# Two closing pairs interleaved, and the work around a stage change re-ordered, in a fast-matrix-product kernel

### Which function is being tuned?

```python
def L0(x):                       # F = 2752, rank 16, one adapter per sequence
    gate = x @ W_gate.T + 0.5 * (x @ A_gate[a].T) @ B_gate[a].T
    up   = x @ W_up.T   + 0.5 * (x @ A_up[a].T)   @ B_up[a].T
    act  = silu(gate) * up
    return act @ W_down.T + 0.5 * (act @ A_down[a].T) @ B_down[a].T
def L1(x, language):             # 8 experts of rank 16, two gated per token
    gates = top-2 softmax of x @ Wr.T + 5.0 * one_hot(language)
    return x @ W.T + 2.0 * sum over experts e of gates[e] * (x @ A[e].T) @ B[e].T
x = x + L0(x)
x = x + L1(x, language)
```

### What was edited?

The last two gate pairs (20 and 21) are run side by side, where before pair 21 followed behind pair 20. For this the product 5 of pair 21 goes to the free bank `ex`, and pair 19's block b12 is copied out by ScalarE (`keep_b12`) before its buffer is written again. The down operands are loaded in another order, and rounded and split at other steps. The rank-16 part of DOWN moves behind all seven products of the first two down pairs. The last activations and variants (`act1`, `make_t`) move to later steps of DOWN. A slot of the raw ring now waits for the last direct read of its weights and for the sum of product 3, and no longer for the split of product 3. In OUT, the rounding and splitting of the first operands is put at other steps, and the remainder of the gated h (`split_h`) comes ahead of `take_v`.

```diff
...
     last = PAIRS[stage] - 1
-    for p in range(3, last):
+    for p in range(3, last - (stage == GATE)):
         at += products((p, 5), (p, 6), (p + 1, 1), (p, 7)) + terms(p, 11) + products((p + 1, 2)) + terms(p, 22)
         at += products((p, 4)) + terms(p, 21) + products((p, 3)) + terms(p, 12)
+    if stage == GATE:
+        p, q = last - 1, last
+        at += products((p, 5), (q, 1), (p, 6), (q, 2), (q, 5), (p, 7)) + terms(p, 11, 22) + products((q, 6), (p, 4))
+        at += terms(p, 21) + products((q, 7), (p, 3)) + terms(p, 12) + products((q, 4)) + terms(q, 11, 22, 21)
+        return at + products((q, 3)) + terms(q, 12)
     at += products((last, 5), (last, 6), (last, 3), (last, 7)) + terms(last, 11, 22, 12)
...
             if g == 0 and duo == 0:
-                at += head(1, 2) + both(5, 6) + [("L", g, 0)] + both(7, 4, 3)
+                at += head(1, 2) + both(5, 6, 7, 4, 3) + [("L", g, 0)]
             elif g + 1 < LAST_GROUP:
...
-V_STEPS = ({1: (-7, -6), 2: (-5, -4), 5: (-1, 0), 6: (1, 2), 3: (3, 4), 7: (5, 6), 4: (7, 8)},
+V_STEPS = ({1: (-8, -7), 2: (-6, -5), 5: (-4, -3), 6: (-1, 0), 7: (1, 2), 4: (4, 5), 3: (7, 8)},
            {1: (19, 20), 2: (22, 23), 5: (24, 25), 6: (27, 28), 7: (29, 30), 4: (32, 33), 3: (35, 36)},
...
-    return max(step_no(half, stage, p, j) for j in range(1, 8)) + 1
+    return max(step_no(half, stage, p, j) for j in (1, 2, 5, 6, 7, 4)) + 1
...
         def bank_b(p):
-            return ex[:, 0, :] if p == 1 else bc[:, 0, :]
+            return ex[:, 0, :] if p in (1, PAIRS[GATE] - 1) else bc[:, 0, :]
...
             st = GATE if t < T_DOWN else DOWN if t < T_OUT else OUT
-            eng.wait_ge(w_ready, pair_split(of, st, (t - (0, T_DOWN, T_OUT)[st]) // 2))
+            p = (t - (0, T_DOWN, T_OUT)[st]) // 2
+            eng.wait_ge(w_ready, pair_split(of, st, p))
+            eng.wait_ge(sum_ready, sum_no(of, st, p, 3))
...
                 for i in range(FT // 2):
-                    for j in (1, 5, 2, 3, 7, 6, 4):
+                    for j in (1, 5, 2, 3, 7, 6, 4) if i + 1 < FT // 2 else (2, 3, 1, 5, 7, 6, 4):
                         store_variant(half, i, j)
...
                         gather_lb(1)
-                for k, js in ((7, (7, 4)), (5, (5, 6)), (6, (2, 3))):
+                for k, js in ((6, (2, 3)), (7, (7, 4)), (5, (5, 6))):
                     for j in js:
...
                 load_v(half, 0, 1)
+                load_v(half, 0, 2)
                 load_w(half, 0)
-                load_v(half, 0, 2)
+                load_v(half, 0, 5)
                 load_w(half, 1)
-                for j in (5, 6, 3):
+                for j in (6, 7, 4, 3):
                     load_v(half, 0, j)
...
                                  ).then_inc(ad_in, 16)
-                load_v(half, 0, 7)
-                load_v(half, 0, 4)
                 for g in range(LAST_GROUP):
...
                         pe.wait_ge(expert_read, 2 * half)
+                elif j == 5 and p == PAIRS[GATE] - 1:
+                    pe.wait_ge(tail_sum, CHUNKS * (half + 1))
                 elif j == 5 and g:
...
                     g = pair_no(half, GATE, PAIRS[GATE] - 1)
-                    pe.wait_ge({1: a_read, 2: c_read, 5: (b_read, d_read)[p]}[j], g + 1 if j == 5 else g + p)
+                    pe.wait_ge({1: a_read, 2: c_read, 5: (b_read, d_read)[p]}[j], g + p)
...
+            def keep_b12(half):
+
+                sc.wait_ge(act1_done, (PAIRS[GATE] - 1) * half + PAIRS[GATE] - 3)
+                sc.wait_ge(stored[7], stored_no(half, FT // 2 - 3))
+                copy(variant(7, FT // 2 - 2), buf(1, 0, 1)).then_inc(b12_kept, 1)
+                sc.wait_ge(b12_kept, half + 1)
+
             def keep(half, st, p, j):
...
                             sc.wait_ge(stored[3], stored_no(half, (p - 3) // 2))
-                        sc.wait_ge(t_made, made_no(half, (p - 3) // 2, 7 if s else 6))
+                        if p == PAIRS[GATE] - 1:
+                            keep_b12(half)
+                        sc.wait_ge(t_made, made_no(half, (p - 3) // 2, (5 if p == PAIRS[GATE] - 1 else 7) if s else 6))
                     if p >= 3 and j == 7:
...
                             round_lb(half, 0)
-                        elif j == 5 and p >= 3:
+                        elif j == 5 and 3 <= p < PAIRS[GATE] - 1:
                             round_lb(half, p)
...
                             round_lb(half, 1)
+                        if p == PAIRS[GATE] - 2:
+                            round_lb(half, p + 1)
                         sc.wait_ge(d_read, g + 1)
...
                             round_b_down(half, at // 2 - 25)
-                        if at in (4, 16, 45):
-                            round_ad(half, (4, 16, 45).index(at))
+                        if at in (9, 16, 45):
+                            round_ad(half, (9, 16, 45).index(at))
                         at -= BEGIN_LAST
...
                             minus_ldown(half)
-                        if at in (16, 17):
-                            round_x(half, OUT, 1, 2 * (at - 16))
-                            round_x(half, OUT, 1, 2 * (at - 16) + 1)
-                        if at in (20, 21):
-                            round_x(half, OUT, 5, at - 20)
-                        if at in (26, 27):
-                            round_x(half, OUT, 2, 2 * (at - 26))
-                            round_x(half, OUT, 2, 2 * (at - 26) + 1)
+                        if at in (16, 17, 18, 19):
+                            round_x(half, OUT, 1, at - 16)
+                        if at in (24, 26):
+                            round_x(half, OUT, 5, at // 2 - 12)
+                        if at == 27:
+                            round_x(half, OUT, 2, 0)
+                            round_x(half, OUT, 2, 1)
                     elif kind == "L" and p == LAST_GROUP:
...
                         ahead(half, BEFORE[OUT] + STEP[OUT][(p, j)])
+                        if (p, j) == (0, 1):
+                            round_x(half, OUT, 2, 2)
+                            round_x(half, OUT, 2, 3)
                         if (p, j) in PREPARE[OUT]:
...
                     dve.wait_ge(sum_ready, sum_no(half, st, p, 5))
+                if j == 5:
+                    behind = sums_pair(half, st, p)
+                    if behind:
+                        dve.wait_ge(w_ready, step_no(*behind, 3) + 1)
                 {5: lambda: add(s, a21, a22), 6: lambda: less(s, s, a11),
                  7: lambda: less(a21, a11, a21), 3: lambda: less(s, a12, s)}[j]().then_inc(sum_ready, 1)
+
+            def sums_pair(half, st, p):
+
+                if p >= 2:
+                    return half, st, p - 2
+                if st == GATE:
+                    return (half - 1, OUT, PAIRS[OUT] - 1 - p) if half else None
+                return half, st - 1, PAIRS[st - 1] - 2 + p
...
                             take_v(half, GATE, p)
-                            if p > 2 and p % 2:
+                            if 2 < p < PAIRS[GATE] - 1 and p % 2:
                                 make_t(half, (p - 3) // 2, 6)
...
                             ahead(half, STEP[GATE][(p, j)])
-                        if j == 5 and p > 2:
+                        if j == 5 and 2 < p < PAIRS[GATE] - 1:
                             act1(half, p - 1)
                             make_t(half, (p - 2) // 2 if p % 2 == 0 else (p - 3) // 2, 7 if p % 2 else 5)
-                        if j == 6 and p > 2 and p % 2:
+                        if j == 6 and 2 < p < PAIRS[GATE] - 1 and p % 2:
                             make_t(half, (p - 3) // 2, 4)
...
                             tail_product(half)
-                        elif j == 5 and p >= 3:
+                        elif j == 5 and 3 <= p < PAIRS[GATE] - 1:
                             split_lb(half, p)
...
                         take_d(half, GATE, p, xr[:, 6, CH:NT] if p == 0 else None)
+                        if p == PAIRS[GATE] - 2:
+                            split_lb(half, p + 1)
                         if p == 1:
...
                         ahead(half, BEFORE[DOWN] + at)
-                        if at == 3:
+                        if at == 1:
+                            act1(half, PAIRS[GATE] - 2)
+                            make_t(half, FT // 2 - 2, 7)
+                        if at in (2, 3):
+                            make_t(half, FT // 2 - 2, 6 if at == 2 else 4)
+                        if at == 9:
                             nc.vector.memset(ranks[:, :, P:P + P // 2].bitcast(F32), 0.0)
                             nc.vector.memset(ranks[:, :, 5 * P // 2:7 * P // 2].bitcast(F32), 0.0)
-                        if at == 6:
                             nc.vector.memset(ldown, 0.0).then_inc(ldown_cleared, 1)
-                        if at in (6, 17, 46):
-                            split_ad(half, (6, 17, 46).index(at))
-                        if at == 7:
-                            act1(half, PAIRS[GATE] - 1)
```

(39 more changed lines are left out.)

### Where does the old version spend its time?

The page is one execution under the profiler, slowest core; times in us unless marked ns, Lnnn a source line. Parts: engine busy times, 40 slices in busy tenths (PEclk is TensorE's granted clock), DMA queues, the critical chain, the costliest instruction groups (busy, mean ns, idle before and its releaser), DMA issues.

```text
span 1653.7 us, 19727 instructions
## 1 busy us (share of the span) xinstructions
PE 1596.6 (97%) x6904; PEld 1305.4 (79%) x6904; DVE 1167.4 (71%) x1810; ACT 666.5 (40%) x1094; POOL 143.9 (9%) x234
## 2 busy tenths in 40 slices
PE   6999999999999999989999999999999999999999
PEld 5788888888877888777877888888888778877777
DVE  7776666666695868787596666666667869687864
ACT  5543333333452424344355433333334425243532
POOL 4011000010001000000200001101100100000011
PEclk9999999999999999999999999999999999999999
DMA  5235333333454534223723343333335544433154
GB/s 195 69 118 217 114 106 105 106 105 112 156 202 154 202 89 153 90 90 134 157 64 104 106 168 106 110 113 107 110 112 189 186 164 151 128 113 119 65 139 73
DMA packets 99780, 210.99 MB, mean 128 GB/s; under 512 B 9794, under 2 KB 42818, under 8 KB 99682
## 3 DMA queue, kind: packets, MB, share of 16 engines
q1 hardware_dynamic: 79104, 147.48, 27.0%
q0 software_dynamic: 20576, 62.25, 11.9%
q10 hardware_dynamic: 2, 0.00, 0.0%
HBM read 152.54 MB, written 60.03 MB: 129 GB/s over the span
## 4 chain that ended last, share of the span: by engine, by line
PE 80%; DVE 12%; issue 3%; ACT 2%; DMA 2%; SPq 1%; DVEq 0%; ACTq 0%
PE chain L903 32%; PE cd L903 12%; PE bc L903 11%; PE chain L855 11%; PE bc L855 4%; PE cd L855 4%; DVE xv_lo L1326 3%; PE ex L873 3%; DVE wv_lo L1326 2%; DVE xr L1332 2%; DVE xr L1329 1%; DMA stage<-w_down 1%; PE bc L917 1%; DVE xb L1329 1%; PE cd L917 1%
## 5 line engine op out<-in xcount | busy, mean ns | idle before, releaser
L903 PE MATMUL chain<-xv_hi,wv_hi 128*128 128x512 f32 x864 | 342.8, 397 | 26.6 <-ACT xb L1005 13.5
L1326 DVE TENSOR_TENSOR wv_lo<-stage,wv_hi 128x512 fp32r<-128x512 f32 (+1 forms) x312 | 210.0, 675 | 224.1 <-ACT wv_hi L1005 223.8
L903 PE MATMUL chain<-xv_lo,wv_hi 128*128 128x512 f32 x864 | 340.7, 394 | 0.0
L903 PE MATMUL chain<-xv_hi,wv_lo 128*128 128x512 f32 x864 | 340.1, 394 | 0.0
L1005 ACT ACTIVATE wv_hi<-stage 128x512 fp32r<-128x512 f32 (+1 forms) x312 | 192.4, 618 | 346.6 <-PE cd L903 98.5
L1326 DVE TENSOR_TENSOR wv_lo<-sums,wv_hi 128x512 fp32r<-128x512 f32 (+1 forms) x234 | 158.3, 676 | 137.6 <-ACT wv_hi L1005 137.5
L1005 ACT ACTIVATE wv_hi<-sums 128x512 fp32r<-128x512 f32 (+1 forms) x234 | 144.1, 618 | 251.4 <-PE chain L855 105.2
L903 PEld LDWEIGHTS chain<-xv_hi,wv_hi 128*128 128x128 f32 x864 | 164.6, 191 | 66.8 <-ACT xb L1005 17.5
L1005 ACT ACTIVATE xb<-chain 128x512 f32<-128x512 f32 x171 | 101.7, 595 | 243.1 <-PE chain L903 141.2
L903 PEld LDWEIGHTS chain<-xv_hi,wv_lo 128*128 128x128 f32 x864 | 164.6, 190 | 35.1
L903 PEld LDWEIGHTS chain<-xv_lo,wv_hi 128*128 128x128 f32 x864 | 164.7, 191 | 34.0
(11 more groups left out here) (150 smaller groups left out, 2470.4 us busy)
## 6 DMA issues: line engine op xcount, KB each, us to landing
stage<-w_gu SPq DMA_DIRECT2D x86, 512.0 KB, 4.5
xv_lo<-act_dram SPq DMA_DIRECT2D x28, 1024.0 KB, 8.0
act_dram<-xr POOLq DMA_DIRECT2D x92, 256.0 KB, 2.3
stage<-w_down SPq DMA_DIRECT2D x16, 1024.0 KB, 6.6
act_dram<-xb POOLq DMA_DIRECT2D x62, 256.0 KB, 2.3
xv_lo<-act_dram SPq DMA_DIRECT2D x14, 768.0 KB, 4.5
xb<-lb_dram SPq DMA_DIRECT2D x132, 64.0 KB, 4.3
xr<-x_t SPq DMA_DIRECT2D x32, 256.0 KB, 6.7
```

What stands on the lines that cost most here:

```text
L903: mm = nc.tensor.matmul(out_bank, wv[w][:, n % WRING, k * P:(k + 1) * P], x_operand(j, a, k), start=opens and first, stop=last, skip_group ...
L1326: return nc.vector.tensor_tensor(dst, whole, high.bitcast(F32), ALU.subtract)
```

### How fast was the old version?

| | kernel before |
|---|---|
| time, median of 3 | 1652.44 us |
| profiled execution | 1655.33 us, span 1653.7 us |
| granted clock of TensorE, mean of the run | 0.987 |
| TensorE busy | 1596.6 us, 97% |
| VectorE busy | 1167.4 us, 71% |
| ScalarE busy | 666.5 us, 40% |
| 452 to 480 us: TensorE busy, clock | 28.00 of 28 us, 1.00 |
| 480 to 540 us: TensorE busy, clock | 53.24 of 60 us, 0.91 |
| 1296 to 1356 us: TensorE busy, clock | 53.21 of 60 us, 0.91 |
| 835 to 1268 us: TensorE busy, clock | 428.88 of 433 us, 1.00 |

### What happened to the run time?

New time over old: 0.9848, so faster.

The changed kernel takes 1628.00 us (median of 4 runs, 1626.25 to 1628.41), the kernel before beside it 1652.49 us (1651.47 to 1652.91). The ratio is 0.9848, with a 95% interval of 0.9836 to 0.9859: 24.5 us less. The forecast was 1631.5 us, in a range of 1625 to 1641.

A forecast was written before the change was run, and what follows sets the result against it. TensorE, busy 97% of the span, was taken as the bound. The sum was 1652.4 - 23.0 (11.5 us in each half) + 1.6 = 1631.0 us; the prediction was 1631.5 us, range 1625 to 1641.

The forecast's parts named there:

- both waits and the slow matmuls would go: Behind the stage change: TensorE's 4.0 and 2.7 us waits and 2.9 + 1.9 us of slow matmuls vanish, 11.5 us per half.
- interleaving the last two gate pairs is what frees the operands in time: Last two gate pairs: interleaving frees operand regions up to three products earlier, spreading the splits; part of 11.5 us per half.
- the second wait came from VectorE's backlog: Just after the stage change: the 2.7 us wait for a split down operand comes from VectorE working without a gap.
- the rank part's move takes the first wait away: DOWN's rank part: starting six products (about 16 us) later helps both waits vanish, the first being 4.0 us.
- the new order costs 0.8 us per half at the last pair's rank operand: Last gate pair: rank-16 operand ready some 4.0 us after the term's start, wanted after 3.2; about 0.8 us lost per half.
- the way to the other side: Side-by-side order: VectorE and ScalarE miss bank reads by 2 us each, costing 12 to 14 us per half; slower: 0.04.
- slots and OUT count nothing: Out stage: finer spread of its operands may save or cost a microsecond, counted as nothing; the slots got no term.

### Why was the prediction right, and where it wasn't?

**The main cause.** The kernel gained 24.5 us (1652.5 to 1628.0 us), and about four fifths of it lies just behind the change from the GATE to the DOWN stage, in both halves. There TensorE had stood for 4.0 and 2.7 us, and matmuls behind these waits ran slow (10.15 us for rank matmuls that take 7.25 elsewhere, 7.34 for chain products that take 5.45). In the changed kernel TensorE is busy for 59.73 us of the 60 after 480 us, at a granted clock of 1.00, where it was busy for 53.24 us at 0.91. What did it is the order of VectorE's work: the down operands loaded and split in the order of their use, the last activation and the rank operands behind them, and the rank matmuls last. With just that put into the kernel before, and none of the rest, both waits were gone and the time was 1635.1 us beside 1654.1.

**That both waits and the slow matmuls would go, 11.5 us per half (6.7 of waits, 4.8 of slow matmuls): right.** From the tail terms of GATE to the second rank group the changed kernel saves 10.2 us; with the 0.9 and 0.3 us of new small waits that is 11.4. Behind the 4.0 us wait the granted clock was 0.50 from 494 to 498 us, which is the 1.2 GHz level, and the rank matmuls started 0.43 us apart; from 500 us on they started 0.23 us apart. The Trainium skill ("TensorE: Matmul & The Clock Gate", Part 1) says that the array's clock falls from 2.4 to 1.2 GHz when it idles. This case's trace agrees.

**That interleaving the last two gate pairs is what frees the operands in time: wrong.** This step failed though the sum held. With everything of the change but the interleaving the kernel took 1625.9 us (ratio 0.9827, the changed kernel's 0.9848) and had no wait at the stage change. Loading and splitting the operands in the order of their use, with the last activation and the rank part behind them, was enough. The interleaving even costs 1.0 us per half: the stretch that the changed kernel does in 509.2 us took 508.1 without it. I read the diff's largest part as the cause. Yet in the kernel before TensorE had no wait at the products 5 and 6, whose operands the interleaving frees sooner, so that there was nothing there to win.

**That the second wait came from VectorE's backlog: wrong.** VectorE had a gap of 2.03 us two steps ahead of it:

```profile
506.58 0.69 DVE L1329 TENSOR_TENSOR xr<-xr,chain 128x512 f32<-128x512 f32 x1 [2.03 <-PE chain L855]
507.24 0.69 DVE L1326 TENSOR_TENSOR wv_lo<-sums,wv_hi 128x512 fp32r<-128x512 f32 x1
507.85 1.22 DVE L1326 TENSOR_TENSOR xv_lo<-xv_lo,xv_hi 128x1024 fp32r<-128x1024 f32 x1
509.30 0.69 DVE L1329 TENSOR_TENSOR xr<-xr,chain 128x512 f32<-128x512 f32 x1 [0.23 <-PE chain L855]
509.96 0.69 DVE L1326 TENSOR_TENSOR wv_lo<-sums,wv_hi 128x512 fp32r<-128x512 f32 x1
510.57 1.22 DVE L1326 TENSOR_TENSOR xv_lo<-xv_lo,xv_hi 128x1024 fp32r<-128x1024 f32 x1
```

The last split of operand 4 stood in the program behind the eviction of the product just ahead of product 4. So eviction, weight split and operand split (0.66 + 0.61 + 1.22 us and two short gaps, 2.67 us together) lay between the two products, however idle VectorE had been. With operand 4 put back to its old steps in the changed kernel, and operand 3 two steps later, the wait of 2.67 us returned, and one of 3.30 us for operand 3, which stood alike; the time was 1644.6 us. What cured the second wait is thus the one line that splits operand 4 three steps sooner.

**That the rank part's move takes the first wait away: only with the rest.** The first wait was a backlog, as I said: VectorE had no gap from 471 to 499 us. But the last activation was no part of it: it ran at 496.5 us, behind the split of the rank operands at 492.6. Moved alone, the rank part left the kernel at 1653.7 us (ratio 0.9999): product 7 waited for 4.9 us in its place, for an operand that was split behind that of product 3, which is used last. And VectorE is as full in the changed kernel, where it has no gap from 472 to 499 us and TensorE waits for none of these operands. What changed is that the operand wanted next is split first.

**That the new order costs 0.8 us per half at the last pair's rank operand: right.** It costs 0.92 us: the operand came 4.06 us after the start of the term before it, and TensorE wanted it after 3.14 (forecast: 4.0 and 3.2). The larger new waits of 2 us and more that I gave as the way to the other side did not come; beside this one there is one of 0.3 us.

**That slots and OUT count nothing: wrong, by about 2.3 us in the first half and 3.4 in the second.** The forecast was 3.5 us too high, and this is where: the stage change brought 10.2 us per half net, where 10.7 was forecast, and these parts came on top. Slots freed sooner bring down weights in time for VectorE; with the old rule VectorE waited 4.3 us for them late in DOWN instead of 1.6, a 1.9 us wait of TensorE came back, and the kernel took 1632.0 us (the intervals overlap with the changed kernel's). The finer steps of the OUT operands remove a wait of 1.7 us late in DOWN and give most of it back: the wait at the start of OUT grows from 3.07 to 4.26 us, and with them undone the kernel took 1627.5 us. That wait ends with ScalarE's copy out of the bank, which stands behind ScalarE's rounding of sums that VectorE has just made; VectorE has no gap there from 715 to 738 us. In the changed kernel:

```profile
729.28 2.13 ACT L1014 ACTIVATE xv_hi<-xr 128x1024 fp32r<-128x1024 f32 x2 [2.70 <-DVE xr L1354]
...
731.32 0.58 ACT L1014 ACTIVATE xb<-chain 128x512 f32<-128x512 f32 x1
...
731.95 0.80 PE L912 MATMUL chain<-xv_hi,wv_hi 128*128 128x512 f32 x1 [4.26 <-ACT xb L1014]
```

The third part is `split_h` ahead of `take_v`. It was not run alone, and its price is read from the traces: from the gates' transposes to the expert matmuls those with it show 6.3 to 6.4 us (766.4 - 760.1 in the changed kernel) and those without it 7.6 to 7.7 (779.5 - 771.8 before), so that it gives some 1.3 us per half.

Left open: whether the order of the operands would have been enough with the rank part and the last activation in their old places. That wasn't tried.

### What carries over to other kernels?

When one engine prepares operands for another, write down for each product the step at which its operand is wanted and the step behind which its preparation stands in the program. A preparation that stands behind the eviction of the product just ahead of its use cannot be hidden by spare time of the engine: that was 2.7 us here, eviction and splits together, and one line of step numbers cured it. A wait that ends on a backlog moves to the next product if only the work that is wanted first is put further back. And time that is saved ahead of a stretch that another engine bounds can come back there as a wait, as most of the 1.7 us here did.

### What did the runs show of the hardware?

A wait of 3.06 us at the start of OUT was followed by a clock of 0.91 over 740 to 760 us in the kernel before, and, in the changed kernel with the old OUT steps, a wait of 3.07 us at the same place was followed by a clock of 1.00 (728 to 748 us). With a wait of 4.26 us, the changed kernel had 0.83 from 728 to 748 us, and with one of 2.67 us the kernel before had 0.79 from 512 to 520 us. So a wait's length alone did not tell what the slow matmuls behind it cost.

```profile
740.00:760.00 20.00, 16.94 (x68) 13.42 (x66) 16.86 (x23) 10.47 (x16) 0.00 (x0) 0.91 0.38 129
```

```profile
728.00:748.00 20.00, 16.93 (x79) 13.53 (x78) 17.58 (x25) 11.89 (x19) 0.00 (x0) 1.00 0.54 185
```

The first row is the kernel before, the second the changed kernel with the old OUT steps: TensorE is busy as long in both, and got through 68 matmuls in the one and 79 in the other.
